# A three-batch expert dispatch regrouped: chunk 13 in the second batch, class tokens beside the last chunk, B and C spread by one transfer

**Profiler page.** The page is one execution under the profiler, slowest core; times in us unless marked ns, Lnnn a source line. Parts: engine busy times, 40 slices in busy tenths (PEclk is TensorE's granted clock), DMA queues, the critical chain, the costliest instruction groups (busy, mean ns, idle before and its releaser), DMA issues.

```text
span 604.9 us, 7179 instructions
## 1 busy us (share of the span) xinstructions
PE 539.5 (89%) x1961; PEld 301.6 (50%) x1961; DVE 389.6 (64%) x833; ACT 253.1 (42%) x495; POOL 164.2 (27%) x145
## 2 busy tenths in 40 slices
PE   6899989999999999999989899648989893999990
PEld 2334334444443444444434344236878783888880
DVE  1121877879879889889999798977883630222220
ACT  0134534544444445355344453572434542344430
POOL 0000000000000000000038782007877476355443
PEclk9899999999999999999999899956999998899996
DMA  8978999999999999999999997876556665676620
GB/s 340 361 245 191 329 268 300 347 264 296 326 262 317 304 242 363 290 261 360 281 267 371 262 344 220 194 212 148 158 160 189 166 200 158 199 204 197 189 91 0
DMA packets 47271, 149.41 MB, mean 247 GB/s; under 512 B 7072, under 2 KB 20051, under 8 KB 45184
## 3 DMA queue, kind: packets, MB, share of 16 engines
q1 hardware_dynamic: 41648, 138.36, 76.0%
q0 software_dynamic: 4512, 8.87, 4.3%
q10 hardware_dynamic: 1072, 1.73, 0.8%
HBM read 138.55 MB, written 11.10 MB: 247 GB/s over the span
## 4 chain that ended last, share of the span: by engine, by line
PE 56%; DMA 16%; DVE 13%; issue 5%; DVEq 4%; SPq 2%; ACT 1%; ACTq 1%; POOL 1%; POOLq 0%
PE ps L397 24%; DMA ring<-x_main 10%; PE ps_up L526 9%; PE ps L538 9%; DVEq L773 4%; DMA bc_scratch<-bcs 3%; DMA par<-late 2%; DVE dB L845 2%; PE ps L484 2%; PE ps L405 2%; DVE dB L839 2%; PE ps L462 1%; PE ps_up L441 1%; PE ps L517 1%; PE ps_up L436 1%
## 5 line engine op out<-in xcount | busy, mean ns | idle before, releaser
L397 PE MATMUL ps<-ring,wt 128*128 128x512 f32 x576 | 273.5, 611 | 10.2 <-DMA wt<-w_main 6.0
L1177 POOL DMA_INDIRECT expert_scratch<-hrow,slot x65 | 89.7, 1379 | 372.8 <-DVE slot L1016 353.6
L397 PEld LDWEIGHTS ps<-ring,wt 128*128 128x128 f32 x576 | 104.2, 192 | 137.7 <-issue 120.4
L1185 POOL DMA_INDIRECT tokens_out<-ys,ring x76 | 74.3, 978 | 58.4 <-DVE ys L1084 39.8
L526 PE MATMUL ps_up<-wt,ring 128*128 128x256 f32 x304 | 77.2, 400 | 2.5 <-ACT wt L702 1.9
L1084 DVE SCALAR_TENSOR_TENSOR ys<-ps,ring 128x128 f32<-128x128 f32 x76 | 23.1, 345 | 78.2 <-PE ps L549 78.2
L538 PE MATMUL ps<-ring 128*128 128x256 f32 x304 | 72.7, 382 | 0.3 <-ACT wt L715 0.3
L891 DVE TENSOR_TENSOR_SCAN dB<-dA,dB 128x2080 f32<-128x2080 f32 x16 | 71.9, 4492 | 1.5
L668 ACT ACTIVATE dA<-delta,acol 128x256 f32<-128x256 f32 x128 | 52.8, 495 | 33.2 <-DVE delta L903 33.2
L526 PEld LDWEIGHTS ps_up<-wt,ring 128*128 128x128 f32 x304 | 58.1, 202 | 10.1 <-issue 3.1
L538 PEld LDWEIGHTS ps<-ring 128*128 128x128 f32 x304 | 58.5, 193 | 8.8 <-issue 0.6
(11 more groups left out here) (165 smaller groups left out, 496.8 us busy)
## 6 DMA issues: line engine op xcount, KB each, us to landing
ring<-x_main SPq DMA_DIRECT2D x96, 768.0 KB, 12.5
bcr<-bc_scratch SPq DMA_DIRECT2D x32, 1040.0 KB, 11.0
ring<-w SPq DMA_DIRECT2D x76, 256.0 KB, 3.0
ring<-expert_scratch SPq DMA_DIRECT2D x38, 138.0 KB, 2.8
ring_rem<-x_rem SPq DMA_DIRECT2D x16, 96.0 KB, 16.0
tokens_out<-ys,ring POOLq DMA_INDIRECT x76, 3.1
wt<-w_main ACTq DMA_DIRECT2D x6, 192.0 KB, 9.4
expert_scratch<-hrow,slot POOLq DMA_INDIRECT x65, 6.4
```

The costliest lines, as they stand in the source:

```text
L397: m = pe.matmul(psT[c % 2][:, :], wt[:, t, :], ring[:, t // SK, (t % SK) * CW:(t % SK + 1) * CW], start=(t == 0), stop=False)
L1177: nc.gpsimd.indirect_dma_start(out=xsd, out_offset=bass.IndirectOffsetOnAxis(ap=slot[:, t:t + 1], axis=0), in_=hrow[:, t, :], in_offset=No ...
L1185: nc.gpsimd.indirect_dma_start(out=out.rearrange("b l d -> (b l) d"), out_offset=bass.IndirectOffsetOnAxis(ap=x[:, O_TK:O_TK + 1].bitcast( ...
```

**Timings so far.**

| what | value |
|---|---|
| median of three runs | 606.76 us (606.42 to 609.18) |
| the profiled execution | 606.91 us, span 604.9 us |
| TensorE matmul busy | 539.5 us (89%) |
| VectorE, ScalarE, GpSimd busy | 389.6, 253.1, 164.2 us |
| TensorE idle time ended by normalised rows (line 1072), from 400 us on | 21.9 us, the longest 10.1 |
| VectorE idle time ended by the spread of B and C | 4.4 us |
| spread of B and C, issue to landing, median | 11.0 us |
| TensorE busy in 420 to 435, 435 to 450, 450 to 465, 465 to 480 us | 14.18, 13.73, 13.21, 13.12 us of 15 |
| two neighbouring expert steps start at | 536.75 and 540.65 us |

**Reference program.**

```python
h = tokens(x)                                  # patches @ W + b, class token, times position: (128, 65, 128)
h = h + attn(layernorm(h))
h = h + ffn(layernorm(h))

# attn: v, hs = split(x @ in_proj.T); v, hs = silu(conv3(v)), silu(conv3(hs))
#   dt, B, C = split(hs @ hs_proj.T)           # B, C: 8 states per token
#   delta = softplus(dt @ dt_proj.T + 2 * dt_proj_b)
#   x = exp(delta * A) * x + delta * B * hs    # along the 65 tokens, 64 channels x 8 states
#   y = sum(x * C) + hs * D_param
#   out = concat(v, y) @ out_proj.T
# ffn: 6 experts, one per token (the largest gate); w1 128x512, exact gelu, w2 512x128
#   out = gate * (gelu(layernorm(x, gamma) @ w1[e]) @ w2[e])
```

**Change tried.** The second batch ends at tile 56 instead of 52, so it takes in chunk 13, and has 12 expert steps instead of 10; the last has 9 tiles and 15 steps instead of 13 tiles and 17. TensorE projects the class tokens right behind chunk 15, into other columns of the same bank, and their row conversion stands beside that of chunk 15. The orders of all engines behind the chunks are written anew. The scratch of B and C holds 16 copies (8 of each half), written by two transfers, and one transfer fills all 128 partitions.

```diff
@@ -35,7 +35,7 @@
 HW = HB * LP
 
 
-BATCH = [(0, 32), (32, 52), (52, NT)]
+BATCH = [(0, 32), (32, 56), (56, NT)]
 LAST = len(BATCH) - 1
 
 XR = 256
@@ -48,6 +48,8 @@
 NXT = SURE[LAST]
 NX = max(NXB)
 NU, NW, NY, NN = 14, 3, 6, 4
+
+NR = 8
 EPS = 1e-5
 GATE_EPS = 1e-9
@@ -133,7 +135,7 @@
         ys_sb = sb("ys", [128, NY, 2, D])
         pad = sb("pad", [128, 2, RW])
         zcls = sb("zcls", [128, 2, G, HB])
-        h2T = sb("h2T", [128, CW])
+        h2T = sb("h2T", [128, CW + 128])
         hrow = sb("hrow", [128, NT, RW])
         bst = sb("bst", [128, TT, 6])
         mv = sb("mv", [128, NT, 2])
@@ -162,7 +164,7 @@
         psZ, psB, psO, psR = ps[2:6]
 
         xsd = nc.dram_tensor("expert_scratch", [(E * RB + 1) * XR, RW], F32).ap()
-        bcd = nc.dram_tensor("bc_scratch", [2, 32, FW], F32).ap()
+        bcd = nc.dram_tensor("bc_scratch", [2, 2 * NR, 2 * NS, FW], F32).ap()
 
 
         flat_ring = ring[:, :, :].rearrange("p a b -> p (a b)")
@@ -229,7 +231,7 @@
         s_zbc = sem("s_zbc")
         s_bc_out = sem("s_bc_out")
         s_bcw = sem("s_bcw")
-        s_bcr = sem("s_bcr")
+        s_bcr = [sem(f"s_bcr{i}") for i in range(2)]
         s_zo = sem("s_zo")
         s_delta = sem("s_delta")
         s_dA = sem("s_dA")
@@ -302,18 +304,19 @@
             def store_bc(k):
                 sp.wait_ge(s_bc_out, k + 1)
                 if k >= 2:
-                    sp.wait_ge(s_bcr, 32 * (k - 1))
-                sp.dma_start(bcd[k % 2], bcs[:, :]).then_inc(s_bcw, 16)
+                    sp.wait_ge(s_bcr[k % 2], 16 * (k // 2))
+                for half in range(2):
+                    src = bcs[16 * half:16 * half + 16, :].rearrange("p (o f) -> p o f", o=1)
+                    sp.dma_start(bcd[k % 2, NR * half:NR * half + NR].rearrange("g j f -> j g f"),
+                                 src.broadcast_to([16, NR, FW])).then_inc(s_bcw, 16)
 
             def spread_bc(k):
-                sp.wait_ge(s_bcw, 16 * (k + 1))
+                sp.wait_ge(s_bcw, 32 * (k + 1))
                 if k >= 2:
                     sp.wait_ge(s_dbu, k - 1)
                     sp.wait_ge(s_hc, k - 1)
-                for half in range(2):
-                    src = bcd[k % 2, 16 * half:16 * half + 16, :].rearrange("(o j) f -> o (j f)", o=1)
-                    sp.dma_start(bcr[CH * half:CH * half + CH, k % 2, :],
-                                 src.broadcast_to([CH, 2 * NS * FW])).then_inc(s_bcr, 16)
+                src = bcd[k % 2].rearrange("g (j o) f -> g o (j f)", o=1)
+                sp.dma_start(bcr[:, k % 2, :], src.broadcast_to([2 * NR, CH // NR, 2 * NS * FW])).then_inc(s_bcr[k % 2], 16)
 
             blocks = xsd.rearrange("(n t p) d -> n p t d", t=2, p=128)
@@ -478,7 +481,7 @@
                 m.then_inc(s_op, 1)
 
             def rows(k):
-                pe.wait_ge(s_h2, k + 1)
+                pe.wait_ge(s_h2, k + 1 if k < G - 1 else G + 1)
                 for t in range(TT):
                     dst = (psR if t < 2 else psO)[:, (t % 2) * IW:(t % 2 + 1) * IW]
                     m = pe.matmul(dst, h2T[:, t * 128:t * 128 + 128], iw[:, :], start=True, stop=True)
@@ -487,16 +490,14 @@
 
             def class_out():
                 pe.wait_ge(s_zc, G)
-                pe.wait_ge(s_hrow, 2 * G)
                 for half in range(2):
                     for i in range(2):
-                        m = pe.matmul(psO[:, 64 * half:64 * half + 64], wo[:, 2 * half + i, :],
+                        m = pe.matmul(psO[:, 384 + 64 * half:448 + 64 * half], wo[:, 2 * half + i, :],
                                       zcls[:, i, :, :].rearrange("p c b -> p (c b)"), start=(i == 0), stop=(i == 1))
                 m.then_inc(s_op, 1)
 
             def class_row():
-                pe.wait_ge(s_h2, G + 1)
-                pe.matmul(psR[:, 0:IW], h2T[:, 0:128], iw[:, :], start=True, stop=True).then_inc(s_tr, 1)
+                pe.matmul(psR[:, 2 * IW:3 * IW], h2T[:, CW:CW + 128], iw[:, :], start=True, stop=True).then_inc(s_tr, 1)
 
             def ranks(b, rows_done):
@@ -578,20 +579,20 @@
             for a in range(1, 5):
                 expert_step(a)
             out_proj(G - 2)
-            expert_step(5)
+            for a in range(5, 7):
+                expert_step(a)
             rows(G - 2)
-            for a in range(6, 9):
+            for a in range(7, 11):
                 expert_step(a)
             out_proj(G - 1)
-            expert_step(9)
-            rows(G - 1)
-            expert_step(10)
             class_out()
             expert_step(11)
+            rows(G - 1)
             class_row()
-            expert_step(12)
+            for a in range(12, 15):
+                expert_step(a)
             ranks(2, G)
-            for a in range(13, NXT + 3):
+            for a in range(15, NXT + 3):
                 expert_step(a)
 
         @block.scalar
@@ -648,7 +649,7 @@
             def bc_and_z(k):
                 act.wait_ge(s_zbc, k + 1)
                 if k >= 1:
-                    act.wait_ge(s_bcw, 16 * k)
+                    act.wait_ge(s_bcw, 32 * k)
                     act.wait_ge(s_delta, k)
                 nc.scalar.activation(bcs[:, :], psB[0:32, 0:FW], ACT.Copy).then_inc(s_bc_out, 1)
                 nc.scalar.activation(eb[:, :], psZ[:, 0:FW], ACT.Abs, bias=b2col)
@@ -671,7 +672,7 @@
 
             def copy_rows(k):
                 for j, src in enumerate((psR, psO)):
-                    act.wait_ge(s_tr, 2 * k + j + 1)
+                    act.wait_ge(s_tr, 2 * k + j + 1 if k < G - 1 else 2 * G + 1)
                     nc.scalar.activation(hrow[:, TT * k + 2 * j:TT * k + 2 * j + 2, 0:IW],
                                          src[:, 0:2 * IW].rearrange("p (t f) -> p t f", t=2), ACT.Copy).then_inc(s_hrow, 1)
@@ -736,35 +737,35 @@
                 if live(c - 1):
                     decay(c - 1)
             rstd(G - 1)
-            route_rstd(1, G - 3)
             class_columns(G - 3)
             silu_tables()
             silu(G - 1)
             log_exp_tables()
             copy_rows(G - 3)
             bc_and_z(G - 1)
+            route_rstd(1, G - 2)
+            decay(G - 1)
             route_exp(1)
-            decay(G - 1)
             gelu_tables()
             for a in range(0, 5):
                 expert_step(a)
             class_columns(G - 2)
-            expert_step(5)
+            for a in range(5, 7):
+                expert_step(a)
             copy_rows(G - 2)
-            for a in range(6, 9):
+            for a in range(7, 11):
                 expert_step(a)
             class_columns(G - 1)
-            expert_step(9)
+            expert_step(11)
             copy_rows(G - 1)
-            expert_step(10)
-            expert_step(11)
-            act.wait_ge(s_tr, 2 * G + 1)
-            nc.scalar.activation(hrow[:, NT - 1, 0:IW], psR[:, 0:IW], ACT.Copy).then_inc(s_hrow, 1)
+            nc.scalar.activation(hrow[:, NT - 1, 0:IW], psR[:, 2 * IW:3 * IW], ACT.Copy).then_inc(s_hrow, 1)
+            expert_step(12)
+            expert_step(13)
             log_exp_tables()
             route_rstd(2, G + 1)
             route_exp(2)
             gelu_tables()
-            for a in range(12, NXT + 2):
+            for a in range(14, NXT + 2):
                 expert_step(a)
 
         @block.vector
@@ -830,7 +831,7 @@
 
             def inputs(k):
                 dr()
-                dve.wait_ge(s_bcr, 32 * (k + 1))
+                dve.wait_ge(s_bcr[k % 2], 16 * (k // 2 + 1))
                 nc.vector.tensor_tensor(by_state(dB[:, :]), du[:, :].rearrange("p (o f) -> p o f", o=1).broadcast_to([128, NS, FW]),
                                         by_state(bcr[:, k % 2, 0:NS * FW]), ALU.mult).then_inc(s_dbu, 1)
@@ -877,7 +878,7 @@
                 i.then_inc(s_conv, 1)
 
             def residual(k):
-                dve.wait_ge(s_op, k + 1)
+                dve.wait_ge(s_op, k + 1 if k < G - 1 else G + 1)
                 if k >= 1:
                     dve.wait_ge(s_tr, 2 * k)
                 for half, src in enumerate((psO, psR)):
@@ -917,9 +918,8 @@
 
             def class_residual():
                 dve.wait_ge(s_op, G + 1)
-                dve.wait_ge(s_tr, 2 * G)
-                nc.vector.tensor_scalar(h2T[:, 0:128].rearrange("p (c h b) -> p h c b", h=2, b=HB),
-                                        psO[:, 0:128].rearrange("p (h c b) -> p h c b", h=2, b=HB), clsp, None,
+                nc.vector.tensor_scalar(h2T[:, CW:CW + 128].rearrange("p (c h b) -> p h c b", h=2, b=HB),
+                                        psO[:, 384:512].rearrange("p (h c b) -> p h c b", h=2, b=HB), clsp, None,
                                         ALU.add).then_inc(s_h2, 1)
 
             def class_stats():
@@ -1124,8 +1124,9 @@
             conv(G - 1)
             residual(G - 3)
             inputs(G - 2)
+            stats(G - 3)
+            softplus(G - 1)
             route_mask(1)
-            softplus(G - 1)
             norm_rows(0)
```

(33 more changed lines are left out.)

**After the run.** Run time went up by 2.6%.

The changed kernel takes 622.75 us (median of 4 runs, 620.75 to 625.2) against 606.59 us for the kernel before beside it: ratio 1.0257, 95% interval 1.0225 to 1.0288. It is about 16 us slower.

The account below looks back on a forecast made before the run. The prediction took TensorE to set the pace through the sixteen chunks, and the order of work to matter behind them. Its sum was 606.76 + 3 - 3 - 1 = about 605.8 us, range 600.5 to 610.5.

Parts of the forecast that it names:

- 3 us lost at the scan: Behind the chunks: routing batch 1, with later mask and exponentials, stands ahead of chunk 14's scan, which comes 3 us later.
- 3 us given back: Interleaved part, 420 to 480 us: class tokens beside chunk 15 save a round trip and stalls; 3 of about 6 us idle.
- 1 us gained from the spread: In the chunks: the new spread moves the same bytes to SBUF; of VectorE's 4.4 us wait for it, 1 us gained.
- TensorE sets the pace: Through the sixteen chunks: TensorE's main matmul group waits only 10.2 us in all, 6.0 of them for the first weights.
- The gap before the last batch: TensorE's 10.1 us wait until 515.04 does not shrink: SyncE's pad stores and loads follow the last weights.
- The strongest way to the other side: Behind the chunks: 24 scatters and the later mask hold VectorE and GpSimd longer, nothing is given back; about 611 us.

**Why the prediction was wrong.**

The main cause of the measured loss is the 3.7 MB of added writes. The change stores B and C of each chunk eight times instead of once (16 copies, eight of each half), and does so while all 16 DMA engines are already 94% busy, from 30 to 380 us, with x and the spreads. Writing such copies cost 7.3 us even where nothing read them and no spread waited for them, and the new way of B and C as a whole, put into the old kernel, 6.5 us. The second cause is the new order behind the chunks, 4.5 us alone. The two ratios add up to 1.0215, about 13 us; the changed kernel was slower by 16.2 us in one measurement and by 13.4 in another.

- **The forecast was 605.8 us, no change, with a range of 600.5 to 610.5; it took 622.75.** The sum was 3 us lost at the scan, 3 us given back, 1 us gained from the spread.
- **The step that failed: "The new spread of B and C moves the same bytes to SBUF", and so brings 1 us.** True of the reads, and the writes were left out: the page shows 138.36 MB on SyncE's queue before and 142.09 after. The reason given was that TensorE sets the pace, as it waited only 10.2 us. That says who ends last now, not how much room the next one has. The DMA row of the page before stood at 9 tenths in nearly every slice of the chunks. The term has the other sign: 6.5 us were lost with the spread alone, and the chunks took 12.1 us longer in one trace of the change and 7.3 in the other, with TensorE waiting 11.3 and 7.3 us more for x. VectorE's wait for the spread, out of which the 1 us was to come, rose from 4.4 to 15.0 us; it does not carry the loss, as it stayed at 4.7 us in the run where the copies were written behind the spread.
- **The scan of chunk 14 comes about 3 us later, because the routing of batch 1 stands ahead of it: right.** It came 3.7 us later, counted from the end of the chunks. With the mask and the exponentials put back ahead of softplus and the decays, the interval from delta to scan fell from 10.9 to 7.6 us and the kernel's time by about 2 to 3 us. The step that starts when this scan ends, at 414.29 us, is the third expert step; the prediction called it the second, which changes nothing in its sum.
- **About 3 us are given back where expert steps alternate with attention, as class tokens need a round trip less: wrong.** From the third step to the last batch the profile shows 1.7 us lost, although the gap at its end shrank by 1.3; a second trace of the same kernel shows 0.5 us won. TensorE's waits for normalised rows between these two points were 5.9 us instead of 3.8. One thing that was not forecast is seen there: the state sum of chunk 14, 2.5 us, had run while VectorE waited for the rows of the first expert step; it was put behind that wait, and VectorE idled 7.33 us there instead of 3.93. What this cost was not measured.
- **The gap before the last batch stays, because the pad stores follow the last weights: right.** TensorE waits 8.8 us instead of 10.1, at the same place in SyncE's order, and the two steps moved ahead of the gap brought nothing, since the 38 steps stay 38.
- **The strongest way to the other side was put at 611 us and for the orders alone;** that is about what the new orders took with the old way of B and C (610.31). The time was missed because the part that was costed in one sentence carried the larger loss.

**What to carry to other kernels.**

Before adding traffic, read the DMA row beside the engine that sets the pace: where both stand at nine tenths, added bytes can cost time, here 7.3 us for 3.7 MB, though TensorE had waited only 4 us for x before. Count bytes written as well as bytes read; a copy made so that one transfer may replace two must earn more than its own writing. And a piece of routing that sits in the idle time of a wait is nearly free there; moved a few lines on, behind that wait, it delays what follows: here the scan came 3.3 us sooner after delta with the mask and the exponentials back in their place, and the kernel's time was 2 to 3 us less.

**What the runs showed of the hardware.**

- One transfer whose source has two outer rows moved about 54 GB/s with the engines one tenth busy, where the same bytes in two transfers to 64 partitions, or in one from 16 outer rows, went at 213 GB/s with all of them busy; the kernel took 1155.64 us instead of 605.86.
- Spreading B and C keeps all 16 DMA engines busy at 213 GB/s, about half of the 410 GB/s of x. The rate was the same with two transfers, where 64 partitions read one copy, and with one transfer from 16 copies, where 8 do, so the number of readers of one copy is not what holds it. What does was not found.
- 3.7 MB of added HBM writes, in rows of 1040 bytes, cost 6.5 to 8.0 us of a 606 us kernel in three forms, where the 16 DMA engines had been 94% busy from 30 to 380 us.
